# Expert counts ahead of the tables, eight banks for the weight differences, the down biases after the last expert product

## The chip, the core and the metric

One core of one Trainium2 chip runs the whole program. The time is the device time of one execution in microseconds; the median of several runs is what is compared. Engines: TensorE (PE in the rows, PEld its weight loads), VectorE (DVE), ScalarE (ACT), GpSimd (POOL) and SyncE (SP). SPq, PEq and so on are the sequencers, which wait, load registers and issue transfers.

## What is computed

An attention block with convolutions, then a mixture of eight experts of which each token takes two. The stretch that the change touches is the second half.

```python
def reference(x, w_qkv, w_dw, w_pw, w_proj, bn_*, W_g, w1, b1, w2, b2):   # x: (8, 128, 16, 16)
    x = x + conv_ref(ln_c(x), ...)            # qkv 1x1, 5x5 depthwise, grouped 1x1, linear attention, projection, batch norm
    t = to_tokens(x)                          # 2048 tokens of 128
    u = ln_t(t)
    logits = u @ W_g                          # 8 experts
    top_w, top_idx = top_k(softmax(logits), 2)
    h = gelu(einsum('bsh,ehf->bsef', u, w1) + b1)          # 128 -> 512, exact gelu
    expert_out = einsum('bsef,efh->bseh', h, w2) + b2      # 512 -> 128
    sel = take_along_axis(expert_out, top_idx[..., None], axis=2)
    return from_tokens(t + einsum('bskh,bsk->bsh', sel, top_w))
```

## The kernel before

Channels or tokens lie on the 128 partitions; the 2048 tokens are worked in CH = 4 chunks of 512 tokens (CT = 4 tiles of 128 each). Every engine has one hand-written program, and semaphores order them against each other; an engine does its own program strictly in the order in which it is written, and that order is what the change edits.

**Choosing.** For each chunk c VectorE runs `statistics`, `choose`, `scales`, `positions`, `gates` and `row_parts` (L869 to L916): the normalisation, the two best experts of each token, and the row that each of the two copies of a token gets in a table in memory, `expert_rows`, in which every expert has a region. `positions` keeps the running count of tokens for each expert in `carry`. ScalarE scales the rows (`rows`, L589) and GpSimd scatters them, 8 indirect transfers for a chunk (L468), 32 in all, counted by `s_sc`. After chunk 0 VectorE also does `norm1(3)`.

**Tables.** After the last chunk VectorE splits the up biases into two fp16 parts (L935 to L939, semaphore `s_sel`), and then builds the tables (L942 to L960): `ptab`, where each expert's rows end, `etab`, the expert of each of the TILES = 39 tiles of 128 rows, and `btab`, row and expert in one number. One semaphore, `s_tab`, says that all three are there.

**Splitting the up weights.** w1 is scaled, the row of its biases is taken out, and it is split into an fp16 high part and an fp16 rest. For each of eight experts TensorE makes a product into a bank of PSUM (L1237), ScalarE copies it to fp16 (L625, `s_w1h`), VectorE subtracts the copy from the bank (L970, `s_w1l`). There are four banks for the eight, so product n waits for difference n - 4. The biases then go by a transfer into row 0 of the split weights (L397, `s_w1b`).

**Down biases.** VectorE makes a matrix of gates (L964 to L966, `s_gg`), TensorE turns it (L1244, 16 transposes), ScalarE copies it (`gT`, L628), TensorE multiplies it with the biases b2 (L1249), and VectorE adds the result to `x2` (L975, `s_x2b`).

**SyncE's program in between** (L365 to L410): wait for `s_tab`, load 8 registers from `ptab` (L371), write 8 blocks of padding rows behind the experts' rows (L374), load the first 19 registers of `btab` (`load_tiles`, L379), wait for all differences, issue the bias row (L397), load the other 20 registers, wait for `s_w1b`, issue the weights of tiles 0 to 2 (L391, 256 KB each, inside SBUF), wait for all scatters, issue the rows of tiles 0 to 5 (L386, 65 KB each), then the weights of 3 to 5, and from tile 6 on rows and weights of one tile after the other. Rows have 12 buffers, weights have 6; rows wait for the scatter of the results of the tile 12 before, weights for the up product of the tile 6 before. TensorE's sequencer loads 39 registers from `etab` as well, in two instructions of 19 and 20 (L1263).

**Expert tiles.** For each of the 39 tiles TensorE transposes the rows (`x_transpose`, L1256, three tiles ahead), makes the up product (`up`, L1023, two tiles ahead) and the down product (L1287 to L1290); ScalarE copies the transposed rows, does the gelu (whose table is loaded after the copies of `gT`) and prepares the result; VectorE splits the gelu into two fp16 parts (L982, L984) and finishes the tile (L995); GpSimd scatters it to `rank_rows` (L473).

**End.** When all tiles have been scattered, SyncE and ScalarE load the two ranks of each token (L317), VectorE and GpSimd add them (L322), TensorE turns them back (L1316), VectorE adds `x2` (L1004), SyncE stores.

## Time and profile before

| | us |
|---|---|
| median of 3 runs | 257.77 |
| lowest and highest of them | 256.92, 259.02 |
| the profiled execution, its own time | 258.47 |
| its span, first to last instruction | 256.7 |
| busy: PE, DVE, POOL, ACT | 199.0, 170.9, 145.4, 119.3 |
| mean granted TensorE clock, share of full speed | 0.881 |

The profile is one execution. Its span lies 1.8 us below its own time, and that time lies 0.7 us above the median of the runs. Busy times overlap, since the engines run beside each other. The rows further below are of four kinds: the chain of work that ended last (start, length, what), the engines' timelines (start, length, engine, line and operation, and in brackets the idle time just before and what ended it), answers about one line, and busy times of stretches.

### The profile page before, as it was taken

The page shows a single profiled execution, that of the slowest core. Times are in us where ns is not written, and L with a number is a line of the kernel's source. Part 1 is how long each engine was busy: PE and PEld are TensorE (multiplying, and loading weights), DVE is VectorE, ACT ScalarE, POOL GpSimd, SP SyncE. Part 2 cuts the span into 40 slices and gives each one's busy share as a digit, 9 for nine tenths or more (in the row PEclk, how much of TensorE's full clock was granted, in tenths as well). Part 3 has the DMA queues.
Part 4 walks back from the last instruction along what each step waited for, and adds up shares of the span by engine and source line. Part 5 has one row for each costly group of instructions (what it writes and reads, how often), then busy time and mean ns, then how long its engine had stood idle before and what let it go on. Part 6 is the DMA issues. An engine that isn't in the chain of part 4 may idle for free.

```text
span 256.7 us, 5302 instructions
## 1 busy us (share of the span) xinstructions
PE 199.0 (78%) x1744; PEld 165.9 (65%) x1744; DVE 170.9 (67%) x524; ACT 119.3 (46%) x255; POOL 145.4 (57%) x150
## 2 busy tenths in 40 slices
PE   0389999999999899594954673936999999898052
PEld 0235979998999798554641521405999999897021
DVE  2979856381259342977877878531899999898054
ACT  2474076123300540538478370703788888786000
POOL 3059999599999330002777777100266767667350
PEclk9999999999999999998567575965899999999655
DMA  6900014260011011180111113226787876781283
GB/s 165 350 6 0 3 26 160 82 244 5 0 41 43 1 33 43 33 298 0 52 53 52 52 52 93 67 88 212 234 287 231 270 256 217 259 282 55 78 323 123
DMA packets 21258, 31.25 MB, mean 122 GB/s; under 512 B 3432, under 2 KB 10864, under 8 KB 21104
## 3 DMA queue, kind: packets, MB, share of 16 engines
q1 hardware_dynamic: 18096, 24.12, 28.2%
q0 software_dynamic: 2272, 4.69, 5.5%
q10 hardware_dynamic: 864, 2.10, 2.3%
q8 instruction: 15, 0.25, 0.5%
q14 instruction: 11, 0.09, 0.1%
HBM read 13.92 MB, written 6.73 MB: 80 GB/s over the span
## 4 chain that ended last, share of the span: by engine, by line
PE 22%; DVE 21%; POOL 17%; SPq 12%; DMA 11%; issue 9%; ACT 6%; ACTq 0%; DVEq 0%; POOLq 0%
POOL ar_t L332 15%; PE ps L1070 11%; SPq L391 6%; SPq L386 3%; DMA bandf<-in_band 3%; DMA rank_rows<-ar_t,xs 3%; PE ps L1023 2%; DMA ar_qf<-rank_rows 2%; DVE ar_t L982 2%; DMA xs<-expert_rows 2%; ACT ar_t L601 2%; PE ps L1237 2%; SPq L379 2%; DVE ar_t L995 2%; PE ps L1097 2%
## 5 line engine op out<-in xcount | busy, mean ns | idle before, releaser
L332 POOL TENSOR_TENSOR ar_t<-bandf,pwt 128x640 f32<-128x640 f32 (+1 forms) x56 | 60.3, 1119 | 13.0 <-DVE ar_ln L714 13.0
L473 POOL DMA_INDIRECT rank_rows<-ar_t,xs x39 | 38.9, 996 | 40.0 <-DVE ar_t L995 39.4
L1070 PEld LDWEIGHTS ps<-ar_x,ar_t 128*128 128x128 f32 x480 | 54.4, 190 | 1.7 <-issue 1.3
L1070 PE MATMUL ps<-ar_x,ar_t 128*128 128x128 f32 (+2 forms) x480 | 55.2, 274 | 0.2
L468 POOL DMA_INDIRECT expert_rows<-ar_t,rt x32 | 31.6, 987 | 35.5 <-DVE ar_t L911 27.0
L1023 PE MATMUL ps<-ar_ln 128*128 128x128 f16 x468 | 34.2, 226 | 0.0
L1288 PE MATMUL ps<-w2p,ar_t 128*128 x156 | 32.8, 276 | 0.9 <-DVE ar_t L995 0.9
L1023 PEld LDWEIGHTS ps<-ar_ln 128*128 128x128 f16 x468 | 29.6, 102 | 0.0
L984 DVE SCALAR_TENSOR_TENSOR ar_t<-ar_t 128x512 f16<-128x512 f32 x39 | 27.0, 692 | 1.3
L738 DVE STREAM_TRANSPOSE ar_ln<-ps 128x512 f32<-128x512 f32 x12 | 8.5, 712 | 29.0 <-PE ps L1070 28.8
L490 ACT ACTIVATE ar_t<-ps 128x512 f32<-128x512 f32 x39 | 23.3, 598 | 7.6 <-PE ps L1023 3.0
L490 ACT ACTIVATE kvt<-ps 128x512 f32<-128x512 f32 x16 | 8.7, 597 | 38.3 <-PE ps L1085 29.3
L982 DVE TENSOR_SCALAR ar_t<-ar_t 128x512 f16<-128x512 f32 x39 | 16.7, 428 | 12.2 <-ACT ar_t L490 9.0
L1287 PE MATMUL ps<-w2p,ar_t 128*128 x117 | 21.9, 221 | 0.0
L490 ACT ACTIVATE ar_ln<-ps 128x256 f16<-128x256 f32 (+1 forms) x43 | 16.9, 396 | 10.3 <-PE ps L1256 9.4
L1288 PEld LDWEIGHTS ps<-w2p,ar_t 128*128 128x128 f16 x156 | 15.5, 99 | 2.4 <-issue 1.4
L1256 PE MATMUL ps<-csh,xs 128*128 128x128 f16 x78 | 11.2, 228 | 7.4 <-DMA xs<-expert_rows 7.4
L490 ACT ACTIVATE ar_ln<-ps,xs 128x128 f32<-128x128 f32 x39 | 14.3, 367 | 4.9 <-PE ps L1288 2.5
L1237 PE MATMUL ps<-ar_ln,cst 128*128 128x512 f32 x16 | 11.3, 871 | 5.5 <-DVE w1p L970 5.5
L442 POOL TENSOR_TENSOR w2p<-wst,w2p 128x512 f16<-128x512 f32 x8 | 9.2, 1160 | 9.3 <-ACT w2p L490 9.2
L995 DVE SCALAR_TENSOR_TENSOR ar_t<-ps,xs,ar_ln 128x128 f32<-128x128 f32 x39 | 13.4, 345 | 1.2 <-ACT ar_ln L490 1.2
L1040 PE MATMUL ps<-ar_ln,wq 128*128 128x512 f32 x24 | 13.0, 653 | 1.0 <-ACT ar_ln L490 0.8
(147 smaller groups left out, 341.7 us busy)
## 6 DMA issues: line engine op xcount, KB each, us to landing
ar_ln<-w1p SPq DMA_DIRECT2D x39, 256.0 KB
xs<-expert_rows SPq DMA_DIRECT2D x39, 65.0 KB, 3.4
wst<-in_w SPq DMA_DIRECT2D x8, 256.0 KB, 3.6
ar_ln<-in_w SPq DMA_DIRECT2D x4, 512.0 KB, 5.9
bandf<-in_band SPq DMA_DIRECT2D x3, 640.0 KB, 7.4
ar_ln<-in_x_tok SPq DMA_DIRECT2D x4, 256.0 KB, 4.0
ar_u<-in_x_ch ACTq DMA_DIRECT2D x1, 1024.0 KB, 4.9
ar_qf<-rank_rows SPq DMA_DIRECT2D x4, 256.0 KB, 4.5
```

Source lines behind the costliest of these rows:

```text
L332: ins = engine.tensor_tensor(out[:, o, g0:g1], band, w.unsqueeze(2).unsqueeze(3).broadcast_to(shape), ALU.mult)
L468: pool.indirect_dma_start(rows_d, bass.IndirectOffsetOnAxis(ap=posu[:, r * NT + t:r * NT + t + 1], axis=0), rr[r][:, t, :], None).then_inc ...
L473: pool.indirect_dma_start(back_d, bass.IndirectOffsetOnAxis(ap=xs[t % XS][:, C + 1:C + 2].bitcast(U32), axis=0), yy[u], None).then_inc(s_y ...
L490: return nc.scalar.activation(out, in_, f, scale=scale)
L982: v.tensor_scalar(hh[b], hg[b], S, None, ALU.mult).then_inc(s_fhh, 1)
L984: v.scalar_tensor_tensor(hl[b], hg[b], S, hh[b], ALU.mult, ALU.subtract).then_inc(s_fhl, 1)
L995: v.scalar_tensor_tensor(yy[u], ps[6 + u % 2][:, 0:C], xs[t % XS][:, C:C + 1], ypart[u % 2], ALU.mult, ALU.add).then_inc(s_y, 1)
L1023: ins = mm_(out, a, b, start=i == 0, stop=i == len(terms) - 1)
L1070: ins = mm_(out[:, :, y0:y1], th[h % 2][:, at:at + P], xpv[ty][:, :, g, y0 + dy:y1 + dy], start=dy == 2, stop=dy == 1)
L1237: mm_(ps[n % 4], const("less0"), w1s[n], start=True, stop=True).then_inc(s_w1m, 1)
L1287: mm_(y[:, C:2 * C], hl[b][:, a], w2p[:, bass.ds(at, C)], start=False, stop=False)
L1288: ins = mm_(y[:, 0:2 * C], hh[b][:, a], w2p[:, bass.ds(at, 2 * C)], start=f == 0, stop=f == FB - 1)
```

## The change

Seven edits, all between the choosing and the end:

- `ptab`, the counts, is copied from `carry` at the end of `positions` of the last chunk, with a semaphore of its own, `s_cnt`; SyncE waits for that ahead of its 8 registers and the padding blocks, and for `s_tab` only ahead of `btab`.
- The up biases are split after chunk 0 and not after chunk 3.
- Each of the eight products of w1 has its own bank, so none waits for a difference. The differences come ahead of the gate matrix on VectorE.
- SyncE loads the 39 registers of `btab` as 18, 6 and 15: the 6 behind the bias row, the 15 behind the rows and weights of tile 5.
- SyncE issues rows 0 and 1, then waits for the bias row, then weights 0, rows 2, weights 1 and 2, rows 3 to 5, weights 3 to 5.
- TensorE turns the gate matrix after its register loads, right ahead of the first tile, into banks 5, 6, 7 and 3; `gT` takes the place of `q1`.
- The products with b2 and the additions to `x2` come after the last tile.

```diff
--- before.py
+++ after.py
@@ -190,8 +190,6 @@
         ot = ar_qf(2 * NTOK)
         otv = ot.rearrange("p (s t c) -> p s t c", s=2, t=NT)
         ar_qf.again()
-        gT = ar_qf(NTOK)
-        ar_qf.again()
         yb = [ar_qf(NTOK) for _ in range(2)]
 
         ar_u = Arena("ar_u", NTOK)
@@ -205,6 +203,7 @@
         xpv = [a.rearrange("p (b g y) -> p b g y", b=B, g=GG) for a in xp]
         ar_x.again()
         q1 = ar_x(NTOK)
+        gT = q1
         tabf = ar_x(2 * TAB * (E + 1))
         otc = [ar_x(CN) for _ in range(2)]
         gg = [ar_x(NT * E) for _ in range(2)]
@@ -253,6 +252,7 @@
         ps = [pairs[i // 2][:, i % 2 * 512:(i % 2 + 1) * 512] for i in range(8)]
         PAIR = [0, 3, 0, 0]
         X_BANK = [0, 1, 4]
+        G_BANK = [5, 6, 7, 3]
 
 
         s_cst, s_wq, s_pw, s_bn, s_bias, s_xch = (sem(n) for n in ("cst_loaded", "wq_loaded", "pw_loaded", "bn_loaded", "bias_loaded", "xch_loaded"))
@@ -278,7 +278,7 @@
         s_tok, s_tn, s_ve2, s_sd2, s_mask, s_pre, s_pos = sem("x2_transposed"), sem("logits_done"), sem("ln2_var"), sem("ln2_std"), sem("choice_masks"), sem("prefix_done"), sem("positions")
         s_rs2, s_xr, s_rhi, s_row0, s_row1, s_gd, s_ge, s_gate, s_start = (sem(n) for n in ("ln2_rstd", "row_normalised", "row_hi", "row0_ready", "row1_ready", "gate_logits", "gate_exp", "gates_ready", "start_zero"))
         s_goes, s_csh, s_xcb = sem("goes_zero"), sem("half_consts_loaded"), sem("xch_shifted")
-        s_sc, s_tab, s_sel = sem("rows_scattered"), sem("tables_ready"), sem("biases_split")
+        s_sc, s_cnt, s_tab, s_sel = sem("rows_scattered"), sem("counts_ready"), sem("tables_ready"), sem("biases_split")
         s_w1s = [sem(f"w1_loaded{i}") for i in range(E // 2)]
         s_w1m, s_w1h, s_w1l, s_w1b = sem("w1_less_row0"), sem("w1_hi"), sem("w1_lo"), sem("b1_in_row0")
         s_gg, s_gt, s_gtc, s_b2m, s_x2b = sem("gate_matrix"), sem("gates_turned"), sem("gates_copied"), sem("b2_mixed"), sem("b2_in_x2")
@@ -367,7 +367,7 @@
                 sp.dma_start(ar_ln.t[:, 2 * i * F:2 * (i + 1) * F], w1_d[:, 2 * i * F:2 * (i + 1) * F]).then_inc(s_w1s[i], 16)
 
             sp.wait_ge(s_padrow, 2)
-            sp.wait_ge(s_tab, 1)
+            sp.wait_ge(s_cnt, 1)
             ends = nc.values_load_multi_w_load_instructions(ptab[0:1, :], engines=[mybir.EngineType.SP], min_val=0, max_val=DUMMY - P,
                                                             skip_runtime_bounds_check_because="an expert has at most all tokens")[1]
             for e in range(E):
@@ -390,21 +390,27 @@
                     sp.wait_ge(s_L1, t - U + 1)
                 sp.dma_start(w1t[t % U], w1p[:, bass.ds(held[t] % E * (2 * F), 2 * F)]).then_inc(s_w1t[t % U], 16)
 
-            load_tiles(0, TILES // 2)
+            sp.wait_ge(s_tab, 1)
+            load_tiles(0, 3 * U)
             sp.wait_ge(s_w1h, E)
             sp.wait_ge(s_w1l, E)
             sp.wait_ge(s_sel, 1)
             sp.dma_start(w1p[0:1, :].rearrange("o (e c) -> o e c", e=E), bhl[0:E, :]).then_inc(s_w1b, 16)
-            load_tiles(TILES // 2, TILES)
-            sp.wait_ge(s_w1b, 16)
-            for t in range(XB):
-                load_weights(t)
+            load_tiles(3 * U, 4 * U)
             sp.wait_ge(s_fill, 16 * (E + 1))
             sp.wait_ge(s_sc, 16 * K * NT)
-            for t in range(U):
+            load_rows(0)
+            load_rows(1)
+            sp.wait_ge(s_w1b, 16)
+            load_weights(0)
+            load_rows(2)
+            load_weights(1)
+            load_weights(2)
+            for t in range(3, U):
                 load_rows(t)
-            for t in range(XB, U):
+            for t in range(3, U):
                 load_weights(t)
+            load_tiles(4 * U, TILES)
             for t in range(U, TILES):
                 load_rows(t)
                 load_weights(t)
@@ -622,10 +628,10 @@
 
             for n in range(E):
                 act.wait_ge(s_w1m, n + 1)
-                copy(w1v[:, n, 0], ps[n % 4]).then_inc(s_w1h, 1)
+                copy(w1v[:, n, 0], ps[n]).then_inc(s_w1h, 1)
             for c in range(CH):
                 act.wait_ge(s_gt, c + 1)
-                copy(gT[0:E, c * CN:(c + 1) * CN], ps[4 + c][0:E, :]).then_inc(s_gtc, 1)
+                copy(gT[0:E, c * CN:(c + 1) * CN], ps[G_BANK[c]][0:E, :]).then_inc(s_gtc, 1)
 
             copy(ypart[0][:, 0:1], const("iota")[:, 0:1], UN, ACT.Gelu)
 
@@ -927,16 +933,18 @@
                 choose(c)
                 scales(c)
                 positions(c)
+                if c + 1 == CH:
+                    v.tensor_copy(ptab[:], carry[CH % 2]).then_inc(s_cnt, 1)
                 gates(c)
                 row_parts(c)
                 if c == 0:
                     norm1(3)
-
-            dve.wait_ge(s_bias, 32)
-            b1, bh, bl = bf[0:E, 0:F], bhl[0:E, 0:F], bhl[0:E, F:2 * F]
-            link(v.tensor_scalar(b1, b1, S, None, ALU.mult))
-            link(v.tensor_copy(bh, b1))
-            v.tensor_tensor(bl, b1, bh, ALU.subtract).then_inc(s_sel, 1)
+                    dve.wait_ge(s_bias, 32)
+                    b1, bh, bl = bf[0:E, 0:F], bhl[0:E, 0:F], bhl[0:E, F:2 * F]
+                    link(v.tensor_scalar(b1, b1, S, None, ALU.mult))
+                    link(v.tensor_copy(bh, b1))
+                    v.tensor_tensor(bl, b1, bh, ALU.subtract).then_inc(s_sel, 1)
+
 
 
             cnt = carry[CH % 2]
@@ -956,23 +964,17 @@
             link(v.reduce_sum(tabs[:, 1], jump, AX.X))
             v.tensor_copy(etab[:], tabs[:, 0])
             link(v.scalar_tensor_tensor(tabs[:, 1], const("jt"), float(P), tabs[:, 1], ALU.mult, ALU.add))
-            v.tensor_copy(ptab[:], cnt)
             v.scalar_tensor_tensor(btab[:], tabs[:, 1], float(E), tabs[:, 0], ALU.mult, ALU.add).then_inc(s_tab, 1)
 
+
+            for n in range(E):
+                dve.wait_ge(s_w1h, n + 1)
+                v.tensor_tensor(w1v[:, n, 1], ps[n], w1v[:, n, 0], ALU.subtract).then_inc(s_w1l, 1)
 
             for r in range(K):
                 ins = v.tensor_tensor(ggv[r], m01f[:, r], rr[r][:, :, C].unsqueeze(2).broadcast_to([P, NT, E]), ALU.mult)
             link(ins)
             v.tensor_tensor(gg[0], gg[0], gg[1], ALU.add).then_inc(s_gg, 1)
-
-            for n in range(E):
-                dve.wait_ge(s_w1h, n + 1)
-                v.tensor_tensor(w1v[:, n, 1], ps[n % 4], w1v[:, n, 0], ALU.subtract).then_inc(s_w1l, 1)
-
-            for c in range(CH):
-                dve.wait_ge(s_b2m, c + 1)
-                a = slice(c * CN, (c + 1) * CN)
-                v.scalar_tensor_tensor(x2[:, a], ps[c], 1 / UN, x2[:, a], ALU.mult, ALU.add).then_inc(s_x2b, 1)
 
             def h_parts(t):
                 b = t % 2
@@ -995,6 +997,11 @@
                 v.scalar_tensor_tensor(yy[u], ps[6 + u % 2][:, 0:C], xs[t % XS][:, C:C + 1], ypart[u % 2], ALU.mult, ALU.add).then_inc(s_y, 1)
 
             over_tiles(dve, step)
+
+            for c in range(CH):
+                dve.wait_ge(s_b2m, c + 1)
+                a = slice(c * CN, (c + 1) * CN)
+                v.scalar_tensor_tensor(x2[:, a], ps[c], 1 / UN, x2[:, a], ALU.mult, ALU.add).then_inc(s_x2b, 1)
 
 
             def result(c):
@@ -1232,21 +1239,11 @@
                     pe.wait_ge(s_otc, 2 * CH)
                 if n % 2 == 0:
                     pe.wait_ge(s_w1s[n // 2], 16)
-                if n >= 4:
-                    pe.wait_ge(s_w1l, n - 3)
-                mm_(ps[n % 4], const("less0"), w1s[n], start=True, stop=True).then_inc(s_w1m, 1)
-            pe.wait_ge(s_gg, 1)
-            pe.wait_ge(s_xr, 2 * CH)
-            pe.wait_ge(s_pos, CH)
-            pe.wait_ge(s_x2, CH)
-            for c in range(CH):
-                for i in range(CT):
-                    ins = nc.tensor.transpose(ps[4 + c][0:E, i * P:(i + 1) * P], ggv[0][:, c * CT + i], ident)
-                ins.then_inc(s_gt, 1)
-            for c in range(CH):
-                pe.wait_ge(s_gtc, c + 1)
-                pe.wait_ge(s_w1l, c + 5)
-                mm_(ps[c], bf[0:E, F:F + C], gT[0:E, c * CN:(c + 1) * CN], start=True, stop=True).then_inc(s_b2m, 1)
+                if n == 4:
+                    pe.wait_ge(s_x2, CH)
+                    pe.wait_ge(s_pos, CH)
+                    pe.wait_ge(s_xr, 2 * CH)
+                mm_(ps[n], const("less0"), w1s[n], start=True, stop=True).then_inc(s_w1m, 1)
 
             def x_transpose(t):
                 pe.wait_ge(s_xl[t % XS], 16 * (t // XS + 1))
@@ -1294,7 +1291,12 @@
             pe.wait_ge(s_wl, WPIECES)
             load_experts(0, TILES // 2)
             load_experts(TILES // 2, TILES)
-            pe.wait_ge(s_x2b, CH)
+            pe.wait_ge(s_w1l, E)
+            pe.wait_ge(s_gg, 1)
+            for c in range(CH):
+                for i in range(CT):
+                    ins = nc.tensor.transpose(ps[G_BANK[c]][0:E, i * P:(i + 1) * P], ggv[0][:, c * CT + i], ident)
+                ins.then_inc(s_gt, 1)
             for t in range(XB):
                 x_transpose(t)
             up(0)
@@ -1309,7 +1311,14 @@
 
             over_tiles(pe, step)
 
+            pe.wait_ge(s_ge1, TILES)
+            for c in range(CH):
+                pe.wait_ge(s_gtc, c + 1)
+                mm_(ps[c], bf[0:E, F:F + C], gT[0:E, c * CN:(c + 1) * CN], start=True, stop=True).then_inc(s_b2m, 1)
+
             for c in range(PC):
+                if c < CH:
+                    pe.wait_ge(s_x2b, c + 1)
                 pe.wait_ge(s_ysum[c % 2], c // 2 + 1)
                 for i in range(PN // P):
                     a = c * PN + i * P
```

## Rows read from the trace of the kernel before

**Rows 1.** Chain that ended last, in order of time: start us, length us, what; 151 to 176 us.
```profile
151.28 0.33 DVE bf L937
...
152.77 0.09 DVE rt L944
...
164.78 0.85 SPq L397
...
165.68 4.70 SPq L379
...
174.41 2.03 DMA xs<-expert_rows
```

**Rows 2.** Stretches: length, busy of PE, PEld, DVE, ACT, POOL; granted clock, DMA share, GB/s.
```profile
161.40:165.00 3.60, 3.60 (x21) 1.96 (x19) 2.09 (x4) 2.81 (x6) 0.00 (x0) 1.00 0.31 60
...
170.00:174.70 4.70, 0.00 (x0) 0.00 (x0) 0.00 (x0) 0.00 (x0) 0.00 (x0) 0.50 0.54 191
```

**Rows 3.** Register loads of SyncE and TensorE by line: ns min/median/max, first and last start.
```profile
L379 SPq TENSOR_LOAD <-btab x2: 1770/3237/4704, 161.6 to 165.7; - x2
...
L1263 PEldq TENSOR_LOAD <-etab x2: 2112/3888/5663, 166.0 to 168.2; - x2
```

**Rows 4.** Timeline of SyncE's queue: start us, length us, issue.
```profile
157.56 3.98 SPq L374 DMA_DIRECT2D expert_rows<-bandf  x8
...
170.58 1.89 SPq L391 DMA_DIRECT2D ar_ln<-w1p  x3
...
178.70 0.40 SPq L386 DMA_DIRECT2D xs<-expert_rows  x1
...
228.16 0.40 SPq L386 DMA_DIRECT2D xs<-expert_rows  x1
```

**Rows 5.** SyncE's waits in 176 to 230 us: total us, times, longest us.
```profile
SPq L386 <- DMA rank_rows<-ar_t,xs: 1.3, 2, 0.9
```

**Rows 6.** Timeline of TensorE: start us, length us, work, idle before it.
```profile
158.01 5.34 PE L1237 MATMUL ps<-ar_ln,cst 128*128 128x512 f32 x8 [5.53 <-DVE w1p L970]
163.18 1.91 PE L1244 MATMUL ps<-cst,ar_x 128*8 128x128 f32 x16
...
176.67 2.77 PE L1023 MATMUL ps<-ar_ln 128*128 128x128 f16 x24
...
184.82 0.28 PE L1256 MATMUL ps<-csh,xs 128*128 128x128 f16 x2
...
221.86 0.28 PE L1256 MATMUL ps<-csh,xs 128*128 128x128 f16 x2 [0.76 <-DMA xs<-expert_rows]
```

**Rows 7.** Timeline of VectorE: start us, length us, work, idle before it.
```profile
123.08 0.88 DVE L873 BATCH_NORM_STATS2 st<-ps 128x6 f32<-128x128 f32 x4
...
156.33 0.20 DVE L960 SCALAR_TENSOR_TENSOR btab<-tabs 128x48 int32<-128x48 f32 x1
...
157.18 2.48 DVE L970 TENSOR_TENSOR w1p<-ps,w1p 128x512 f16<-128x512 f32 x4
...
245.11 0.43 DVE L322 TENSOR_TENSOR ar_qf<-ar_qf 128x256 f32<-128x256 f32 x1 [6.70 <-DMA ar_qf<-rank_rows]
```

**Rows 8.** Timeline of GpSimd: start us, length us, scatter, idle before it.
```profile
130.93 0.96 POOL L468 DMA_INDIRECT expert_rows<-ar_t,rt  x1 [0.30 <-DVE ar_t L911]
...
160.39 0.96 POOL L468 DMA_INDIRECT expert_rows<-ar_t,rt  x1 [0.31 <-issue]
```

**Rows 9.** Scatters of L468 to landing, started 144.8 to 146.1, then 159.1 to 160.4.
```profile
DMA to landing us min/median/max: 2.3/2.3/2.3
...
DMA to landing us min/median/max: 4.6/4.8/4.9
```

**Rows 10.** Timeline of ScalarE: start us, length us, work.
```profile
163.88 2.00 ACT L490 ACTIVATE ar_qf<-ps 8x512 f32<-8x512 f32 x4
165.90 1.28 ACT L490 ACT_TABLE_LOAD   x1
```

**Rows 11.** Groups by line: busy us, mean ns of one, idle before it and its releaser.
```profile
L975 DVE SCALAR_TENSOR_TENSOR ar_t<-ps,ar_t 128x512 f32<-128x512 f32 x4 | 2.8, 692 | 2.4 <-PE ps L1249 2.4
```

## What the change should do to the time

> **What bounds the kernel now.** I read the chain of waits in order of time first, because the change touches one stretch: the end of the choosing up to the first expert tile. In [rows 1] VectorE splits the biases (151.28 to 152.77), builds the tables and takes up the weight differences; after the last of them SyncE issues the bias row (164.78), then sits 4.70 us in a register load and only behind it issues the weights and rows of the first tiles. The first rows that count land 2.03 us after their issue, near 176.4. The busy times by stretch say what this is worth: from 170.0 to 174.7 no compute engine does anything, and TensorE's clock stands at 0.50 of full speed, while in 161.4 to 165.0, with TensorE busy throughout, it is 1.00 [rows 2]. So the stretch is a chain of single waits, most of them on SyncE. The register loads by line explain the longest link: SyncE's load of 19 registers took 1.77 us, the load of 20 took 4.70, and TensorE's two took 2.11 and 5.66 [rows 3]. That is 93 ns a register for the fast one and 235 for the slow one.
>
> Then I looked at what the expert loop hangs on, since a gain ahead of it survives only if the loop can use it. SyncE issues rows and weights of tile 6 at 178.70 and of tile 38 at 228.16 [rows 4], 49.46 us for 32 tiles, of which it waited only 1.3 us for scattered results [rows 5]. Its own pace is so (49.46 - 1.3) / 32 = 1.51 us a tile. TensorE transposes tile 6 at 184.82 and, after a wait of 0.76 us for rows, tile 31 at 221.86 [rows 6]: without that wait (221.10 - 184.82) / 25 = 1.45 us a tile. SyncE is therefore slower than the loop; it starts with a lead of 184.82 - 178.70 = 6.1 us and has used it up at tile 31. Whoever starts the loop earlier has to bring SyncE forward too.
>
> **The change, step by step.**
>
> *Biases split after chunk 0.* The split lasts 1.49 us [rows 1]. It now stands ahead of the statistics of chunk 1, which begin at 123.08 with no idle time before them [rows 7], so nothing hides it: chunks 1 to 3 move back by up to 1.49 us. It is missing behind chunk 3, so the tables begin where they did. The copy of the counts (under 0.2 us) moves into the last chunk, ahead of a wait for ScalarE. The tables are ready at 156.33 + 0.20 = 156.5, as before: sum zero.
>
> *Scatters.* GpSimd runs them back to back from 130.93, where the chain first holds it up, to the last at 160.39 [rows 8]. Later rows move this by 0 at least and 1.49 at most; since the first gap is no longer than the others (0.30 us), part of the delay is absorbed, and I take half, 0.75. The landing took 2.3 us for undisturbed scatters and 4.6 to 4.9 for the last, which ran beside the eight padding blocks (157.56 to 161.54) [rows 4, 9]. These now go out as soon as the counts are there, some 150.5 to 154.5, so I take 2.3: the last scatter lands at 160.39 + 0.75 + 2.3 = 163.4. Bounds: 162.7 (no shift) and 166.8 (1.49 and 4.9).
>
> *Eight banks.* Products 4 to 7 waited 5.53 us for VectorE and ended at 163.35 [rows 6]. Now they follow the first four directly: those ended at 158.01 - 5.53 = 152.5, plus 1.49 from the chunks is 154.0, plus 5.34 is 159.3. The differences need 2.48 / 4 = 0.62 us each [rows 7]: eight from 156.5 end at 161.5, and product 7 with its copy and difference at about 160.6, so VectorE sets the end: 161.5 instead of 164.7.
>
> *SyncE.* The bias row is issued at 161.5 and takes 0.85 [rows 1], the load of 6 registers 0.6 at the fast rate (1.4 at the slow one): 163.0. The load of 18 (1.7 to 4.2 us from 156.5) lies under the differences. So the last scatter, at 163.4, is what SyncE waits for now, and rows 0 go out at 163.5. That the bias row has landed when weights 0 are due, 1.4 us later, is bounded by the landings of [rows 9]: 0 with 2.3, a stall of about 1.7 with 4.9. I take 0. The twelve transfers of the first six tiles took 178.70 - 170.58 = 8.12 us [rows 4], 0.68 each; they end at 171.6. Then comes the load of 15 registers, which was ahead of them: 1.4 us at the fast rate, 3.5 at the slow one. The slow loads are the ones of 20 registers; 15 is nearer to the load of 19, so I take 1.4. With 0.2 for the step, rows of tile 6 are issued at 173.2 instead of 178.70: 5.5 us earlier (3.4 with the slow rate).
>
> The Trainium skill speaks against this choice: "Runtime: NRT & Kernel Launch", section "Instruction fetch mechanics", gives about 200 ns a register for such loads even in bulk. The fast load here, 93 ns, does not agree [rows 3]. By the page's figure the 15 registers would cost an estimated 3.0 us instead of 1.4 and the gain below would be 1.6 us smaller.
>
> *TensorE and ScalarE.* The register loads of 2.11 and 5.66 us can begin at 156.5 and end at 164.4; before, they began at 166.0, behind the b2 products. Then come the 16 transposes of the gate matrix: 1.91 us at a clock of 1.00 [rows 2, 6], twice that, 3.8, at 0.50. TensorE has then been idle for 5 us as in the 4.7 us of [rows 2], so I take 3.8: 168.2. ScalarE's last copy (2.00 / 4 = 0.5), the gelu's table (1.28) [rows 10] and the copy of tile 0's rows (about 0.5) follow, none covered: the first up product comes at 170.5 instead of 176.67. Rows 2, the fourth transfer, land at 163.5 + 3 x 0.68 + 2.03 = 167.6, so here TensorE and ScalarE come last, not the rows. The loop starts 6.2 us earlier.
>
> *Down biases last.* Four additions busy VectorE for 2.8 us and wait 2.4 us for their products [rows 11]; ahead of the loop they cost nothing, as the register loads covered them. Behind it they lie under the return of the results, where VectorE is idle for 6.70 us [rows 7]. 5.2 is less than 6.70: nothing. Were that cover gone, they would cost up to 5.2.
>
> *Sum.* The loop can end by two limits. By SyncE: rows of tile 38 at 173.2 + 32 x 1.51 = 221.5 instead of 228.16, and VectorE's last tile ended at 245.11 - 6.70 = 238.4, 10.2 us after that issue; so 231.7, a gain of 6.7. By compute: 6.2 plus the 0.76 that tile 31 waited, 7.0, and up to 1.4 more if the first two up products (2.77 us for 24 matmuls) run at the full clock. SyncE comes last: gain 6.7 us, from 258.47 of the profiled execution to 251.8. That execution lies 0.7 above the median of the runs, so 257.77 - 6.7 = 251.1.
>
> **Rivals.**
>
> *A. The last register load is slow* (235 ns a register). For: two of four loads were, and both are second loads of their table, as this one is. Against: both had 20 registers. Rows of tile 6 at 175.3, gain 6.7 - 2.1 = 4.6: 253.2. The page named above would have every such load slow, and make this rival 1.6 us dear, not 2.1; no row bears out a load of 200 ns a register.
>
> *B. SyncE keeps up,* say because its longer issues do not recur, and compute sets the end: gain 7.0 to 8.4, 249.4 to 250.8. For: the lead at tile 6 is still some 5 us (184.82 - 6.2 against 173.2). Against: 1.51 against 1.45 us a tile over 32 tiles.
>
> *C. The split of the register loads doesn't bring SyncE forward,* and there is no change to speak of: the register load of 15 waits until the twelve transfers in front of it have landed, as the 4.70 us load may have waited for the bias row in front of it. The last weights go out at 171, land 4.9 later at most, and 1.4 follow: tile 6 at 177.5, gain 1.2 + 1.3 = 2.5, 255.3. Against: the load of 19 came right behind eight padding blocks (161.6 after 161.54) and took 1.77.
>
> *D. Slower: the padding blocks, now in the middle of the scatters, hold GpSimd up.* Beside them a scatter took up to 2.6 us longer to land [rows 9]. If GpSimd had to wait for that before the next one, the nine or so still to come would cost 9 x 2.6 = 23 us: 251.1 + 23 = 274. It decides from 6.7 / 9 = 0.75 us a scatter. Against: the scatter at 160.39, beside the blocks, began 0.31 us after its predecessor, as everywhere [rows 8].
>
> **How the numbers follow.** Chances: the forecast 0.46 (its own range 250.8 to 252.5), A 0.20, B 0.14, C 0.12, D 0.08. About 1%, 2.6 us, is what a measurement of this kernel can tell from no change; forecast, A and B are faster by more: 0.80. C is within it: 0.12. D: 0.08. The range goes from 249.0, which leaves out only the far end of B (0.03), to 255.2, which leaves out D and most of C (0.17).
>
> **What would show it.** Right: bias split ahead of the chunk 1 statistics and those 1.5 us later; tables still ready at 156.5; last difference near 161.5; rows 0 issued near 163.5, released by a scatter's landing; the last register load 1.4 us; first up product 170 to 171, preceded by ScalarE's table load; rows of tile 6 near 173; several waits of TensorE for rows in the second half of the loop; the b2 products under the return of the results. Wrong: the load of 15 at 3.5 us or more (A, C); gaps between scatters over 0.3 us from 150 to 155 (D); an idle TensorE in the loop long enough for its clock to fall to 0.50, which would make each tile dearer than any sum above.

## The result, and the profile after

The changed kernel took 254.82 us, the median of four runs (253.97 to 256.04), against 257.55 us for the kernel before in the same set: a ratio of 0.988 with a 95% interval of 0.984 to 0.992. Two more sets, each with its own runs of before, gave 252.81 us against 258.09 (0.980, 0.976 to 0.985) and 253.37 against 258.36 (0.981, 0.977 to 0.985). It is faster by 2.7 to 5.3 us; 6.7 had been forecast, which would have been a ratio of 0.974, outside all three intervals. (Medians are of all executions and ratios of the fast ones alone, and two of the profiles below, those with the counts late and with the bias split early, are of slow executions, over 1.5% longer than the fastest of their kernel.)

The profiled execution took 253.97 us, its span is 252.2: 4.5 us less than the profiled execution of before on both counts. These are the rows that answer to those of before. First the chain of waits in order of time (start, length, what):

```profile
156.79 4.80 DVE w1p L972 x8
161.65 0.86 SPq L398
162.56 2.00 SPq L379
164.88 0.37 SPq L386
...
172.83 1.98 SPq L379
...
191.95 5.45 DMA xs<-expert_rows
...
236.80 6.90 DMA ar_qf<-rank_rows
```

The register load of 4.70 us of [rows 1] is gone; two of 2.00 and 1.98 us stand in its place, one ahead of the first rows and one behind the first twelve transfers. A slow landing of rows stands in the middle of the loop. The chain of before has one too, but much later:

```profile
217.81 4.01 DMA xs<-expert_rows
```

In the changed kernel the loop's part of the chain runs along SyncE's issues up to the landing of 5.45 us and behind it along the work of VectorE; so in this execution SyncE's issues bound the loop only up to tile 18. SyncE's timeline (start, length, issue) answers to [rows 4]; the waits for results of [rows 5] are gone:

```profile
151.19 3.98 SPq L374 DMA_DIRECT2D expert_rows<-bandf  x8
...
164.88 0.96 SPq L386 DMA_DIRECT2D xs<-expert_rows  x2
...
170.96 1.83 SPq L391 DMA_DIRECT2D ar_ln<-w1p  x3
175.03 0.34 SPq L386 DMA_DIRECT2D xs<-expert_rows  x1
...
221.58 0.40 SPq L386 DMA_DIRECT2D xs<-expert_rows  x1
```

The padding blocks go out 6.4 us earlier, rows 0 at 164.88 instead of 172.77, rows of tile 6 at 175.03 instead of 178.70, of tile 38 at 221.58 instead of 228.16. Between the weights that end at 172.79 and tile 6 lies the load of 15 registers. TensorE's timeline (in brackets the idle time before, and what ended it):

```profile
149.33 8.41 PE L1246 MATMUL ps<-ar_ln,cst 128*128 128x512 f32 x15
164.41 3.57 PE L1298 MATMUL ps<-cst,ar_x 128*8 128x128 f32 x16 [6.67 <-issue]
...
170.45 2.74 PE L1030 MATMUL ps<-ar_ln 128*128 128x128 f16 x24 [1.27 <-ACT ar_ln L496]
...
180.93 0.28 PE L1253 MATMUL ps<-csh,xs 128*128 128x128 f16 x2 [0.35 <-DMA xs<-expert_rows]
...
231.76 4.14 PE L1317 MATMUL ps<-ar_x,bf 8*128 8x512 f32 x8
```

The products of the split run through without the 5.53 us wait of [rows 6], the first up product starts 6.2 us earlier, and the b2 products stand at the end. TensorE's waits from 170 to 230 us, by line (total, times, longest), hold one entry for rows on PE:

```profile
PE ps L1253 <- DMA xs<-expert_rows: 2.0, 3, 1.4
```

They are at tiles 8, 13 and 18, whose rows landed 3.3, 3.9 and 5.45 us after their issue; after that none. The stretches (columns as in [rows 2]) show TensorE idle ahead of the gate transposes, these at half clock, and the first up products between the two levels:

```profile
157.80:164.40 6.60, 0.00 (x0) 0.02 (x1) 4.47 (x10) 0.57 (x1) 3.83 (x4) 0.65 0.17 53
164.40:168.00 3.60, 3.59 (x19) 2.30 (x20) 0.00 (x0) 1.76 (x3) 0.00 (x0) 0.50 0.36 111
...
170.40:175.00 4.60, 4.55 (x53) 4.51 (x54) 2.23 (x5) 2.76 (x7) 0.00 (x0) 0.67 0.62 214
```

VectorE's timeline, and below it GpSimd's with the landing of the last four scatters, in place of [rows 7 to 9]:

```profile
125.07 0.87 DVE L879 BATCH_NORM_STATS2 st<-ps 128x6 f32<-128x128 f32 x4
...
156.58 0.21 DVE L967 SCALAR_TENSOR_TENSOR btab<-tabs 128x48 int32<-128x48 f32 x1
156.71 4.87 DVE L972 TENSOR_TENSOR w1p<-ps,w1p 128x512 f16<-128x512 f32 x8
...
235.94 0.69 DVE L1004 SCALAR_TENSOR_TENSOR ar_t<-ps,ar_t 128x512 f32<-128x512 f32 x1 [0.61 <-PE ps L1317]
239.30 0.43 DVE L322 TENSOR_TENSOR ar_qf<-ar_qf 128x256 f32<-128x256 f32 x1 [2.67 <-DMA ar_qf<-rank_rows]
```

```profile
132.53 1.17 POOL L474 DMA_INDIRECT expert_rows<-ar_t,rt  x1 [1.51 <-DVE ar_t L917]
...
161.89 0.96 POOL L474 DMA_INDIRECT expert_rows<-ar_t,rt  x1 [0.30 <-issue]
...
DMA to landing us min/median/max: 2.3/2.3/2.4
```

Where the time went, in these two executions: the first up product starts 6.2 us earlier; VectorE finishes the last tile at 232.62 instead of 238.4, 5.8 earlier; the span ends 4.5 earlier, as the return of the results took 1.3 us longer (19.5 us from the last tile to the end instead of 18.3). The longer return belongs to this execution and not to the change: in the two other profiles of this same kernel it took 17.9 us.

### The profile page after: what moved, and what is told of

It is laid out like the page before. It is cut to its first block, busy times and chain, and to the rows that moved or that the text cites. A ratio compares the mean times of both kernels' runs of the same rounds, so it can differ in the third digit from the quotient of the medians.

```text
span 252.2 us, 5302 instructions
## 1 busy us (share of the span) xinstructions
PE 200.3 (79%) x1744; PEld 166.8 (66%) x1744; DVE 170.1 (67%) x524; ACT 119.7 (47%) x255; POOL 145.1 (58%) x150
## 4 chain that ended last, share of the span: by engine, by line
DVE 23%; PE 18%; POOL 17%; SPq 11%; issue 11%; DMA 10%; ACT 6%; ACTq 0%; DVEq 0%; POOLq 0%
POOL ar_t L332 15%; PE ps L1077 11%; SPq L391 5%; DVE ar_t L984 4%; SPq L386 4%; DMA bandf<-in_band 3%; DVE ar_t L997 3%; DMA ar_qf<-rank_rows 3%; ACT ar_t L607 2%; DMA xs<-expert_rows 2%; DVE w1p L972 2%; SPq L379 2%; PE ps L1104 2%; DVE ar_ln L754 2%; PE ps L1117 1%
## 5 line engine op out<-in xcount | busy, mean ns | idle before, releaser
L1285 PE MATMUL ps<-w2p,ar_t 128*128 x156 | 32.1, 273 | 0.9 <-DVE ar_t L997 0.9
L1030 PEld LDWEIGHTS ps<-ar_ln 128*128 128x128 f16 x468 | 29.0, 101 | 1.5 <-ACT ar_ln L496 1.5
L1284 PE MATMUL ps<-w2p,ar_t 128*128 x117 | 21.4, 219 | 0.0
L1047 PE MATMUL ps<-ar_ln,wq 128*128 128x512 f32 x24 | 13.8, 688 | 0.7 <-ACT ar_ln L496 0.4
L736 DVE STREAM_TRANSPOSE ar_x<-ar_u 128x512 f32<-128x512 f32 x12 | 13.1, 1091 | 0.4
```

Of the source, the lines that this page charges most:

```text
L1030: ins = mm_(out, a, b, start=i == 0, stop=i == len(terms) - 1)
L1047: mm_(ps[2 + n % 4], wq[:, ty * C:(ty + 1) * C], xnt[:, c * CN:(c + 1) * CN], start=True, stop=True).then_inc(s_qkv, 1)
L1284: mm_(y[:, C:2 * C], hl[b][:, a], w2p[:, bass.ds(at, C)], start=False, stop=False)
L1285: ins = mm_(y[:, 0:2 * C], hh[b][:, a], w2p[:, bass.ds(at, 2 * C)], start=f == 0, stop=f == FB - 1)
```

## The experiments

**Theory 1:** SyncE's register loads of 6 and 15 were put too low (0.6 and 1.4 us; they took 2.00 and 1.98), so the rows of tile 6 and all behind them are late, and each microsecond taken off SyncE there comes off the time. **Rival:** the first up product sets the end, and with it TensorE's own register loads, of which one still takes 5.18 us. **Rival:** the gain is lost behind the loop, and the start matters little.

### The changed kernel once more, and the loads put ahead

e1_after has no edit. e2_loads_ahead:

```diff
             sp.wait_ge(s_tab, 1)
             load_tiles(0, 3 * U)
+            load_tiles(3 * U, 4 * U)
+            load_tiles(4 * U, TILES)
             sp.wait_ge(s_w1h, E)
...
-            load_tiles(3 * U, 4 * U)
...
-            load_tiles(4 * U, TILES)
```

> The changed kernel as it is, beside which the next three are read. One profiled execution of it lay 4.5 us below one of the kernel before, while the medians lie 2.7 apart. Theory 1 (SyncE's register loads: those of 6 and 15 took 2.00 and 1.98 us instead of the 0.6 and 1.4 of the sum, and the loop, paced by SyncE, hands the 1.8 us on): a median 253.5 to 255.5, and again rows of tile 6 issued near 175.0 with TensorE waiting for rows a few times. Theory 2 (the loop's end is set by when rows land, not by when they are issued): the same median, with the long waits at other tiles in this profile. Theory 3 (the end of the kernel, from the last tile on, got 1.3 us longer): the time from VectorE's last tile to the end of the span near 19.6 us again, against 18.3 before.

> The three register loads of SyncE (18, 6, 15) one behind the other as soon as the tables are there, ahead of the wait for the weight differences. Theory 1: they are covered by the differences (156.8 to 161.6), if they take no longer than 4.8 us together; rows 0 go out about 1.3 us earlier (scatters then come last, 164.2) and rows of tile 6 3 us earlier, near 172; the time falls by 1.5 to 2.5 us against the changed kernel. Theory 2: rows go out earlier but the loop ends within 0.5 us of where it did. Theory 3: within 0.5 us too. If a load is slow because TensorE loads registers at the same time (156.8 to 164.3 here), the three take over 6 us and the bias row goes out late: slower by up to 2 us.

Measured, on one chip: 0.980 (0.976 to 0.985) for the first, 0.972 (0.967 to 0.977) for the second, medians 252.81 and 250.86 us; the intervals just overlap. Rows of tile 6 came at 172.65 instead of 175.67, and the last tile ended at 230.70 instead of 231.96. The median fell by two microseconds for 4.0 us of loads that now lie under the weight differences, so not every microsecond comes off. In the second profile of the changed kernel TensorE waited for rows once, 1.7 us, at tile 7, and not at tiles 8, 13 and 18: which rows land late differs from one execution to the next.

### Which of the two loads, and does it add up

e9_six_ahead moves only the load of 6, e10_fifteen_ahead only that of 15, e12_both_ahead is the edit of e2 again, e11_after_again the changed kernel on the same chip.

> The changed kernel as it is, a third set of runs. It has given ratios of 0.988 and 0.980 to the kernel before, which do not overlap by much. If the gain is a property of the kernel and the difference that of two chips and days, this set lies between 0.978 and 0.990. It is the value that the other kernels of this group are held against. Its first rows should be issued at 164.8, the rows of tile 6 at 175.0 to 175.7, the first up product at 170.5, as in its two profiles; only the loop (55.96 and 56.63 us) and the end (17.94 and 19.54 us) should differ from those.

> SyncE's load of 6 registers moves from behind the bias row to right behind the load of 18; the load of 15 stays where it is. Theory 1, that SyncE's pace sets the loop, so that every microsecond on SyncE ahead of the rows of tile 6 counts wherever it lies: the first rows could go 2.0 us earlier but wait for the scatters (164.5), so the rows of tile 6 come at 174.7 instead of 175.3, and the gain is 0.3 to 0.8 us. Rival, that the first up product and so the first rows set the time: 0.3 us at most, as the first rows hardly move. Rival, that the two loads cost the same wherever one lies: 1.0 us.

> SyncE's load of 15 registers moves from behind the first twelve transfers to right behind the load of 18; the load of 6 stays behind the bias row. Theory 1, SyncE's pace sets the loop: the first rows stay at 164.8, the rows of tile 6 come 2.0 us earlier, at 173.0 to 173.6, and the time falls by 1.2 to 2.0 us against the changed kernel. Rival, that the first up product sets it: no change, since neither the first rows nor the product moves. Rival, that the rows are ready long ahead and only their landing matters: under 0.5 us.

> Both loads ahead, on the same chip as the two halves: if the two add up, its gain over the changed kernel is the sum of theirs, 1.5 to 2.5 us, as in the earlier set (0.972 against 0.980, 2.0 us). If the load of 15 alone already gives all of it, the load of 6 is covered by the wait for the scatters.

| | ratio to before | median us | rows 0 | rows 6 | first up product | last tile ends |
|---|---|---|---|---|---|---|
| changed kernel | 0.981 (0.977 to 0.985) | 253.37 | 164.24 | 174.40 | 169.46 | 231.63 |
| load of 6 ahead | 0.978 (0.974 to 0.982) | 252.80 | 164.56 | 175.14 | 170.47 | 232.22 |
| load of 15 ahead | 0.974 (0.969 to 0.979) | 251.27 | 164.46 | 172.60 | 170.02 | 229.97 |
| both ahead | 0.968 (0.964 to 0.972) | 250.71 | 164.41 | 172.69 | 170.29 | 230.27 |

The medians fall by 0.6, 2.1 and 2.7 us. The load of 15 carries most. The 0.6 of the load of 6 is not told apart from nothing: the intervals overlap widely, and in its profile the rows of tile 6 and the last tile come later, not earlier; SyncE waits for the scatters instead, as expected. (The intervals of the first and the third row still overlap a little; those of the first and the last do not.) With the load of 15 ahead, rows 0 and the first up product come 0.2 and 0.6 us later than in the changed kernel, and still the last tile ends 1.7 us earlier: in the changed kernel the first up product does not set the end, SyncE's rows from tile 6 on do. Once the load is out of the way this is no longer so. The chain of that profile runs through the gate transposes and the first up product,

```profile
163.99 3.59 PE ps L1298 x16
```

follows TensorE's work to 201 us, and only then SyncE's issues up to the rows of tile 38. SyncE's timeline with the load of 15 ahead shows the gap closed behind the weights that end at 172.36:

```profile
164.46 0.95 SPq L386 DMA_DIRECT2D xs<-expert_rows  x2
...
170.53 1.83 SPq L391 DMA_DIRECT2D ar_ln<-w1p  x3
172.60 0.41 SPq L386 DMA_DIRECT2D xs<-expert_rows  x1
```

and TensorE's waits for rows in 170 to 230 us fall from 2.0 us to

```profile
PE ps L1253 <- DMA xs<-expert_rows: 0.2, 1, 0.2
```

The loads themselves, by line with one window each (ns min/median/max, first and last start). With the load of 6 ahead, it follows that of 18 and is the smaller of the first two; then the load of 15, behind the transfers:

```profile
L379 SPq TENSOR_LOAD <-btab x2: 1296/1387/1478, 156.9 to 158.4; - x2
...
L379 SPq TENSOR_LOAD <-btab x1: 2188/2188/2188, 172.7 to 172.7; - x1
```

With the load of 15 ahead, 18 and 15 registers side by side, then the load of 6 behind the bias row:

```profile
L379 SPq TENSOR_LOAD <-btab x2: 1415/1442/1468, 156.4 to 157.9; - x2
...
L379 SPq TENSOR_LOAD <-btab x1: 2006/2006/2006, 162.1 to 162.1; - x1
```

So a load of 6 cost 1.30 us behind another load and 2.01 behind the bias row's issue, a load of 15 cost 1.42 and, behind the weights of tile 5, 2.19 (1.98 in the profile above). Here the place counts for 0.6 to 0.8 us, nine registers more for 0.2 at most. Why the place counts is open: it is not every issue, for with the counts late (further below) the load of 18 comes right behind the eight padding blocks and takes 1.62 us, against 1.47 behind a wait.

### TensorE's register loads in another split

```diff
-            load_experts(0, TILES // 2)
-            load_experts(TILES // 2, TILES)
+            load_experts(0, TILES // 2 + 1)
+            load_experts(TILES // 2 + 1, TILES)
```

> TensorE's register loads are of 20 and 19 instead of 19 and 20. If the slow one (5.2 to 5.7 us) is slow because of its 20 registers, the first is slow now; if because it starts at an odd register of the table, both take about 2 us, the gate transposes start near 161.6 and the first up product comes near 169.3, set by rows instead of ScalarE, 1.2 us earlier; if because it is the second load, nothing changes. By theory 1 the time does not move by more than 0.5 us in any of these cases, since SyncE paces the loop; by the view that the first up product sets the end it falls by 1.2 in the middle case.

Measured: 0.980 (0.974 to 0.985), like the changed kernel on the same chip. The register loads by line, of the changed kernel first and then of this one:

```profile
L1260 PEldq TENSOR_LOAD <-etab x2: 2175/3678/5182, 156.8 to 159.1; - x2
```

```profile
L1260 PEldq TENSOR_LOAD <-etab x2: 1602/1788/1975, 156.6 to 158.2; - x2
```

The load of 20 from the start of the table takes 1.60 us and the one of 19 from register 20 on takes 1.98; the load of 20 from register 19 on had taken 5.18. Neither 20 registers nor being the second load makes it slow; what is left is that it began at an odd register. That is shown by leaving out the others: every load on record that began at an odd register began at register 19 and held 20. TensorE's loads end 3.9 us earlier, and nothing came of it: the first up product moved by 0.65 us (169.81), for the gate transposes now wait for the gate matrix, and the transposes of the rows for the rows:

```profile
162.19 3.37 PE L1298 MATMUL ps<-cst,ar_x 128*8 128x128 f32 x16 [5.27 <-DVE ar_x L977]
167.48 0.28 PE L1253 MATMUL ps<-csh,xs 128*128 128x128 f16 x2 [1.92 <-DMA xs<-expert_rows]
```

This is against the rival that TensorE's loads set the time, though weakly, since the first up product hardly moved and rows 0 went out 0.9 us later here than in the changed kernel on this chip (165.63 against 164.76).

### One part of the change undone at a time

The first three versions here ran on one chip without the changed kernel beside them, and on another chip than its second and third set. Their losses are counted from its 0.980 and 0.981. The interval of its first set (0.984 to 0.992) overlaps those of all three, so the sizes are not shown; what moved in the rows is.

**Counts.** SyncE waits for the tables ahead of the counts, as before:

```diff
-            sp.wait_ge(s_cnt, 1)
+            sp.wait_ge(s_tab, 1)
```

> One part undone: SyncE waits for all tables ahead of the counts, as before the change, so the eight padding blocks go out from 157.6 to 161.6 again. If the counts are worth something, the bias row goes out near 163.1 and not 161.5, the last scatters land 2 us later beside the padding blocks (4.6 to 4.9 us instead of 2.3 to 3), rows 0 go out near 167 and rows of tile 6 near 177.5: 2 us worse than the changed kernel (ratio 0.988 where that has 0.980). If the scatters' landing does not depend on the padding blocks, 1.5 us at most.

Measured: 0.990 (0.986 to 0.994), some 2.4 us of the gain lost by that count. The padding blocks start at 157.39, and the bias row, which left at 161.65 in the changed kernel, leaves at 163.16, as the load of 18 registers has to wait for the blocks; rows 0 follow at 166.27 instead of 164.88.

**Banks.** Four banks again (`ps[n % 4]`, with a wait for difference n - 4):

> One part undone: four banks for the eight products, so that product 4 waits for difference 0 behind the tables. Last difference near 164.7, bias row 164.8, rows 0 near 168, rows of tile 6 near 178; TensorE's register loads can only start behind product 7, near 162, and end near 169.5, so the first up product comes at 175.5 instead of 170.5. Theory 1: 3 us worse by SyncE; the first up product's 5 us, with the loop no longer paced by SyncE, would make it 4 to 5 us worse (ratio 0.995 to 1.0).

Measured: 0.983 (0.979 to 0.987), some 0.6 us worse by the middles of the intervals, where more was expected. Differences end at 163.80, rows 0 leave at 166.99, both 2.1 to 2.2 us late, but the first up product only 0.6 (171.02), and not 5 as expected. TensorE's timeline and stretches tell why:

```profile
157.07 5.37 PE L1248 MATMUL ps<-ar_ln,cst 128*128 128x512 f32 x8 [4.16 <-DVE w1p L972]
166.32 1.91 PE L1300 MATMUL ps<-cst,ar_x 128*8 128x128 f32 x16 [3.88 <-issue]
```

```profile
162.40:166.30 3.90, 0.04 (x1) 0.01 (x1) 1.93 (x5) 0.60 (x1) 0.00 (x0) 1.00 0.07 21
166.30:168.20 1.90, 1.88 (x16) 1.32 (x16) 0.00 (x0) 1.25 (x3) 0.00 (x0) 1.00 0.07 15
```

Here the products end later, TensorE's register loads end at 166.1 and so only 1.9 us later (they begin at 158.9, before the last products), TensorE idles for 3.88 us instead of 6.67, the clock stays at 1.00 and the transposes take 1.91 us instead of 3.57. The eight banks give SyncE 2.2 us and take 1.7 back from TensorE. Whether the time itself differs, these runs do not settle: the intervals overlap.

**Down biases.** The b2 products and the additions ahead of the loop again, with the wait for the additions ahead of the first tile:

> One part undone: the products with b2 and the additions to x2 stand ahead of the first tile again, behind the transposes of the gate matrix. The last addition ends near 172.5, and the first up product comes 3 us later, near 173.5. If SyncE paced the loop from tile 6 on, part of this is hidden (rows of tile 6 stay at 175): 1 to 2 us worse; if the first up product sets the end, 3 us. The end of the kernel should get no shorter, since the additions lie under the return of the results.

Measured: 0.993 (0.989 to 0.997), some 3 us worse by the same count. TensorE's timeline:

```profile
163.90 3.57 PE L1298 MATMUL ps<-cst,ar_x 128*8 128x128 f32 x16 [7.61 <-issue]
167.40 3.82 PE L1302 MATMUL ps<-ar_x,bf 8*128 8x512 f32 x8
172.00 0.82 PE L1253 MATMUL ps<-csh,xs 128*128 128x128 f16 x6 [0.78 <-DVE ar_t L982]
```

The first up product comes at 172.87, 2.4 us later, and rows are now there in time (0.3 us of waits). Ahead of the loop these products cost nothing only as long as TensorE's register loads covered them; these now begin 9 us earlier. Whether the down biases or the early counts are worth more is not settled, as the intervals overlap.

**Bias split.** Moved from behind chunk 0 into an idle stretch of VectorE further ahead, behind its `memset`:

```diff
             v.memset(zero, 0.0)
+            dve.wait_ge(s_bias, 32)
+            link(v.tensor_scalar(b1, b1, S, None, ALU.mult))
...
```

> The up biases are split ahead of the sixth Toeplitz result, where VectorE waits for TensorE, and not after chunk 0. The 1.5 us that they cost the chunks should be gone: tables ready at 155.2 instead of 156.8, scatters done about 1 us earlier, TensorE's register loads and with them the first up product 1.5 us earlier. Theory 1: SyncE's chain begins 1 to 1.5 us earlier and the time falls by as much. Theory 2: the loop starts earlier and ends within 0.5 us of where it did. Theory 3: falls by 1 to 1.5, the end being the same length.

Measured: 0.975 (0.968 to 0.981) against 0.980 for the changed kernel on the same chip, intervals overlapping: not settled. In its profile the tables are ready at 155.85, 0.8 us earlier than in that profile; but the unedited kernel had them at 155.83 in another one, so its rows show no more than what executions differ by.

### A version that beats both

Bias split early, SyncE's registers in two loads of 20 and 19 right behind the tables, TensorE's in 20 and 19:

> Three edits together: SyncE loads its registers as 20 and 19 as soon as the tables are there, TensorE loads 20 and 19, the biases are split early. Theory 1 (SyncE's issues pace the loop, so what brings tile 6 forward comes off the time): tables at 155.9, register loads of both engines done by 160, last scatter landed near 163.5, rows of tile 6 near 171.7, first up product near 168; ratio 0.965 to 0.972, 1 us or more better than the loads ahead alone (0.972). Theory 2 (landings set the loop's end): ratio 0.972 and more waits for rows in the loop.

Measured: 249.79 us, 0.970 (0.966 to 0.974), with rows of tile 6 at 171.32 and the first up product at 167.26. It is about as fast as the loads alone put ahead (0.968 and 0.972 in two sets), though its loop starts 3 us earlier: the last tile ends at 230.06 against 230.27. There something else than the start bounds it, and the chain of its profile names it: it follows SyncE's issues without a break from rows 0 (163.18) to the rows of tile 38 (219.64), which land 4.03 us later. From tile 6 on they went out every 1.51 us, and SyncE waited for no results in that stretch. So here SyncE's own pace bounds the loop; no run tried to change it.

## Why the prediction was wrong

**The step that failed is the one named "SyncE"**, in two terms of its sum: "the load of 6 registers 0.6 at the fast rate" and, for the load of 15, "the slow loads are the ones of 20 registers; 15 is nearer to the load of 19, so I take 1.4". They took 2.00 and 1.98 us, 2.0 us more together. Rows of tile 6 went out at 175.03, not at 173.2. Two assumptions were wrong: that a load costs so much a register (6 and 15 registers cost nearly the same, and more where they stood than behind another load), and that the slow rate came with 20 registers (it went with the odd start; the load of 15 starts at 24). That these loads cost time is shown: with both out of the way the medians fell by 2.0 and 2.7 us.

**A second term of the same sum erred nearly as much the other way.** SyncE's pace, put at 1.51 us a tile, was (221.58 - 175.03) / 32 = 1.45, 1.8 us less over 32 tiles. So the rows of tile 38 were on time (221.58, forecast 221.5): two errors cancelled, which is luck. With the measured loads alone the sum would give 6.7 - 2.0 = 4.7 us and 253.8 for the profiled execution, which took 253.97; that agreement is chance too, since the sum then still has the wrong pace. What made this execution longer than 251.8 lies behind the rows of tile 38: the last tile ended 11.0 us after them instead of 10.2, and the return took 1.3 us longer. In the two other profiles of the changed kernel those came as in the sum (rows of tile 38 at 221.72 and 221.11, last tile 231.96 and 231.63), and they took 251.79 and 251.42 us, the forecast 251.8 by the same cancelled errors.

**The step from the profiled execution to the median failed as well.** "That execution lies 0.7 above the median of the runs" holds for the kernel before; each profiled execution of the changed kernel was the fastest of its set, 0.9, 1.0 and 2.0 us below the median. Of the 3.7 us between the forecast 251.1 and the first set's 254.82, some 2.2 are those of the profiled execution and 1.5 this step. How much of it shorter loads would have saved in that set, no run shows.

The Trainium skill, "Runtime: NRT & Kernel Launch", section "Instruction fetch mechanics", puts such loads (`TENSOR_LOAD`) at about 200 ns a register even in bulk. The runs show no one figure: 18 registers took 1.47 us (81 ns each), 15 took 1.98 (132), 6 took 2.00 (333).

**What held:** the tables (forecast 156.5, measured 156.79), the eight differences (161.5, measured 161.57), TensorE's register loads (end at 164.4, measured 164.24), the transposes at half clock (3.8, measured 3.57), the table load of ScalarE ahead of the first up product (170.5, measured 170.45), the scatters' landing once the padding blocks are out of their way (2.3, measured 2.3). The b2 products and additions lie under the return: additions end at 236.63, VectorE is still idle for 2.67 us ahead of the sums at 239.30.

**Terms that missed and hid behind these.** "Part of the delay is absorbed, and I take half, 0.75": nothing was, the last scatter starts 1.50 us later (161.89 against 160.39 of [rows 8]) and lands at 164.2 instead of 163.4, just ahead of the end of the load of 6 at 164.56. With that load ahead, rows 0 still left only at 164.56, held by the scatters; so of the 1.4 us by which rows 0 (164.88) were later than forecast, the load of 6 accounts for some 0.3 alone. Chunk 1's statistics began 2.0 us later (125.07 against 123.08), where 1.5 had been forecast.

**Where the limit lies.** At 1.45 us a tile SyncE goes as fast as the loop, so in this execution the limit is not a SyncE that falls behind over 32 tiles but a lead of only 2.5 us at tile 6 (175.03 to 177.53, where TensorE turns it) instead of 5.4, too small for rows that land up to 5.45 us after their issue. The "several waits" forecast for the second half of the loop came at tiles 8, 13 and 18 instead, and TensorE does not make up what it lost. In the other two profiles the chain leaves SyncE's issues at the rows of tile 7 (landing 3.83 us) and of tile 31 (3.63), so the tile at which it does is a matter of the single execution. With the load of 15 ahead the lead at tile 6 is 4.5 us (172.60 to 177.08), and there are hardly any waits.

**The rivals.** A gave the place of the rows (175.3) and nearly the time (253.2), but not the cause: the load of 15 took 1.98 us, not the 3.5 of 235 ns a register; it was 0.6 dearer than forecast and the load of 6 was 1.4 dearer. B had SyncE right, which keeps up at 1.45 us a tile, but not the end: the gain stayed below 7 in all three sets, and the last tile came 1.7 us earlier with the load of 15 ahead, though the first up product did not. C did not occur: SyncE came forward by 3.7 us, though the load of 15 did cost some 0.6 us more where it stood, behind transfers, than behind another load. D did not occur: the gaps between scatters stayed at 0.30 us beside the padding blocks.

**Still open** is why the first set lies at 0.988 and the two later ones at 0.980 and 0.981. Up to the first up product the profile of the first and that of the second agree within 0.12 us (rows 0 at 164.88 and 164.76, first up product 170.45 and 170.46); they differ in the loop and above all in the return (19.5 and 17.9 us). One profile of each set cannot say whether the sets differ in this: over the profiles of all versions here the return took 17.7 to 19.5 us. What makes it longer in one execution than in another was not tried.

## What to carry to other kernels

Here a register load had to be priced by where it stood and where it started, more than by its registers: try putting all of them behind one another under a wait that is there anyway, and letting each begin at an even place of its table. A term that comes out right in the end may hold two errors: check the terms on the way, and take several profiled executions before a sum is called right or wrong by a microsecond. When the start of a loop is brought forward, count what the producer has issued by then: a lead shorter than the slowest landing turns into stalls of the consumer early in the loop, and they stay. When a hand-over is made faster, look at which engine now idles in front of its next work, for its clock may have fallen.

## What the runs showed of the hardware that I had not expected

- Register loads that began at an odd register of a table took 4.70 and 5.66 us [rows 3] and 5.18 us in the changed kernel, all for 20 registers; all that began at an even one took 0.73 to 2.25 us, for 6 to 20 registers. On TensorE 19 registers took longer than 20 where both began at an even one (1.98 against 1.60 us).
- SyncE's register loads behind the bias row and behind the weights of tile 5 took 0.6 to 0.8 us longer than the same loads behind another load (2.01 against 1.30 us for 6 registers, 1.98 and 2.19 against 1.42 for 15); a load of 18 right behind the eight padding blocks did not (1.62 against 1.47).
- After 3.88 us without work TensorE's transposes ran at a granted clock of 1.00, in 1.91 us; after 6.67 us at 0.50, in 3.57 us.
